# Sixteen expert tiles planned from the counts of six pairs, the rest from all eight

**Profile.** One profiled execution on the slowest core, in us unless ns is written; L12 is line 12 of the kernel. 1 busy time (PEld: TensorE's weight loads), 2 busy tenths in 40 slices (PEclk: granted clock), 3 DMA queues, 4 the chain that ended last, 5 costly groups with the idle time before them and its releaser, 6 DMA issues.

```text
span 489.6 us, 13103 instructions
## 1 busy us (share of the span) xinstructions
PE 421.3 (86%) x3593; PEld 364.7 (74%) x3593; DVE 353.0 (72%) x1509; ACT 247.3 (51%) x696; POOL 180.9 (37%) x235
## 2 busy tenths in 40 slices
PE   0499899999999978999999999678778999999940
PEld 0186677877878757789999998466666889999940
DVE  3447888887888874446989884779884548988844
ACT  1457284563745632207777761555542057777720
POOL 4699500311303112333445452005456314545530
PEclk9979999999999997599999999876776999999995
DMA  7990000000000000032222214101011212222218
GB/s 167 274 208 2 1 1 2 23 7 18 23 1 24 7 18 18 29 77 62 67 74 69 71 52 133 59 1 39 28 43 47 67 50 73 70 65 76 59 49 241
DMA packets 41052, 29.33 MB, mean 60 GB/s; under 512 B 5936, under 2 KB 37456, under 8 KB 41008
## 3 DMA queue, kind: packets, MB, share of 16 engines
q1 hardware_dynamic: 30336, 16.66, 13.3%
q0 software_dynamic: 4544, 9.38, 5.6%
q10 hardware_dynamic: 6128, 2.76, 2.1%
HBM read 16.23 MB, written 12.55 MB: 59 GB/s over the span
## 4 chain that ended last, share of the span: by engine, by line
PE 76%; DVE 10%; ACT 5%; issue 4%; DMA 4%; DVEq 0%; ACTq 0%; POOL 0%; POOLq 0%
PE banks L1595 14%; PE banks L1605 13%; PE banks L431 12%; PE banks L981 3%; PE banks L897 3%; PE banks L973 2%; PE banks L1014 2%; PE banks L1024 2%; DMA x_rows<-in_L_attn_a_x_dram 2%; PE banks L1587 2%; PE banks L915 2%; PE banks L1004 2%; PE banks L933 2%; PE banks L922 2%; PE banks L965 1%
## 5 line engine op out<-in xcount | busy, mean ns | idle before, releaser
L743 POOL DMA_INDIRECT expert_inputs<-ro_rows,ro_slots x64 | 62.4, 976 | 184.0 <-DVE ro_slots L737 169.4
L1574 POOL DMA_INDIRECT expert_results<-ex_y,ex_to x78 | 75.4, 967 | 96.2 <-DVE ex_y L1652 85.1
L1595 PE MATMUL banks<-ex_x_t,ex_w_of_tile 128*128 128x128 f32 x624 | 82.9, 276 | 1.4 <-ACT ex_x_t L1683 1.4
L1605 PE MATMUL banks<-ex_w_of_tile,ex_h 128*128 128x128 f32 x624 | 82.8, 276 | 0.9 <-DVE ex_h L1633 0.9
L1595 PEld LDWEIGHTS banks<-ex_x_t,ex_w_of_tile 128*128 128x128 f32 x624 | 75.9, 192 | 2.4 <-ACT ex_x_t L1683 2.4
L1605 PEld LDWEIGHTS banks<-ex_w_of_tile,ex_h 128*128 128x128 f32 x624 | 75.8, 192 | 1.5 <-issue 1.2
L431 PE MATMUL banks<-const 128*128 128x256 f32 x260 | 67.5, 413 | 0.0
L431 PEld LDWEIGHTS banks<-const 128*128 128x128 f32 x260 | 52.2, 208 | 7.2 <-issue 0.2
L1687 ACT COPY ex_w_of_tile<-w 128x512 f32 x78 | 48.2, 619 | 15.5 <-DVE plan L792 15.5
L1633 DVE TENSOR_SCALAR ex_h<-banks,b 128x128 f32<-128x128 f32 x156 | 46.9, 340 | 4.3 <-PE banks L1595 4.2
L1695 ACT ACTIVATE ex_h<-banks,b 128x128 f32<-128x128 f32 x156 | 48.3, 360 | 2.3 <-PE banks L1595 2.3
(11 more groups left out here) (260 smaller groups left out, 831.0 us busy)
## 6 DMA issues: line engine op xcount, KB each, us to landing
ex_x_in<-expert_inputs SPq DMA_DIRECT2D x78, 65.0 KB
w<-in_L_ffn_W_dram SPq DMA_DIRECT2D x1, 2048.0 KB, 9.7
w<-in_L_ffn_W_dram SPq DMA_DIRECT2D x8, 256.0 KB, 7.2
results<-expert_results SPq DMA_DIRECT2D x6, 256.0 KB, 4.3
expert_results<-ex_y,ex_to POOLq DMA_INDIRECT x78
expert_inputs<-zero_rows SPq DMA_DIRECT2D x2, 520.0 KB, 9.0
expert_inputs<-ro_rows,ro_slots POOLq DMA_INDIRECT x64, 2.4
results<-expert_results SPq DMA_DIRECT2D x2, 512.0 KB, 5.8
```

The lines of the kernel that those rows point to most:

```text
L743: self.nc.gpsimd.indirect_dma_start(rows_out[:, :], bass.IndirectOffsetOnAxis(ap=self.slots[n.k % SETS][:, 2 * u + k:2 * u + k + 1], axis= ...
L1574: nc.gpsimd.indirect_dma_start(rows_out[:, :], bass.IndirectOffsetOnAxis(ap=to[j][:], axis=0), y[j][:], None).then_inc(stored[j], 16)
L1595: mm = pe.matmul(h_ps[j % 2][f // 2][:, P * (f % 2):P * (f % 2) + P], w1[j % GROUP][:, P * f:P * f + P], x_t[j % 2][:], start=True, stop=True)
L1605: mm = pe.matmul(y_ps[j % 2][:, 0:D], h[j % 2][:, f, :], w2[j][:, D * f:D * f + D], start=(f == 0), stop=(f == FB - 1))
```

**Starting point.**

- time, median of 3 runs: 491.69 us (491.54 to 494.53)
- profiled execution: 491.54 us, span 489.6 us
- busy share of the span: PE, DVE, ACT, POOL: 86%, 72%, 51%, 37%
- chain that ended last, by engine: PE, DVE, ACT: 76%, 10%, 5%
- of it the unread products (L431): 12%
- 197 to 220 us (last routing, plan): PE busy, DVE busy, granted clock: 22.29 us, 10.13 us, 0.80
- 371 to 395 us (the same, second time): 23.54 us, 10.22 us, 0.88
- 178 to 197 us (last attention pair): 13.11 us, 10.08 us, 0.79

**Reference program.**

```python
x = x + attn_a(_layernorm(x))          # gated slot attention, 4 heads
x = x + ffn(_layernorm(x))             # mixture of experts
x = x + attn_b(_layernorm(x))          # diagonal complex state space
x = x + ffn(_layernorm(x))             # the same experts again

def ffn(x):
    logits = jnp.einsum('bsd,de->bse', x, router_w) + router_b
    topk_scores, topk_idx = jax.lax.top_k(logits, 2)
    topk_gates = jax.nn.softmax(topk_scores, axis=-1)
    onehot = jax.nn.one_hot(topk_idx, 8, dtype=x.dtype)
    combine = jnp.einsum('bsk,bske->bse', topk_gates, onehot)
    # for every expert: out += combine_e * (relu(x @ W1 + b1) @ W2 + b2),  W1: 128x512, W2: 512x128
```

**Patch.** The plan is made in two parts. The early part uses the counts after six pairs: the number of full tiles of each expert (rounded down), of which the first 16 tiles are planned. It runs on VectorE in the last pair of the attention, and after the seventh pair's places in the state-space layer. The first experts' weights are copied before the last pair's routing, and tiles begin while pairs seven and eight are not yet all scattered. The last pair's logits, marks, places and gates (first time only) and the rest of the plan (both times) go between the results of tiles 0 to 6; its scatter goes before the result scatter of tile 2 (first time) or 0 (second time). The zero tails are all issued by SyncE, between tile loads. The unread products before the tiles are gone (28 and 34 at the tiles' start, and 8 in the first routing). The three first groups of tiles are unrolled, and the tile transposes use one PSUM bank in place of two. The maps of the state-space layer are made in the attention's last pair.

```diff
+SCATTER_AT = 2, 0
+PLAN_AT = 2, 0
+EARLY = 16
+EARLY_GROUPS = EARLY // GROUP - 1
...
+    def early_plan(self, dve):
+        v, m = self.nc.vector, self.m
+        self.rounded(dve, 0.5 / P - 0.5)
+        self.own(dve, v.tensor_tensor_scan(self.tiles_to[:], m.c["ones"][:, 0:E], self.tiles[:], 0.0, ALU.mult, ALU.add))
+        self.own(dve, v.tensor_tensor(self.tiles[:], self.tiles_to[:], self.tiles[:], ALU.subtract))
+        self.own(dve, v.tensor_scalar(self.untaken[:], self.tiles_to[:], float(EARLY), None, ALU.min))
+        self.own(dve, v.scalar_tensor_tensor(self.untaken[:], self.tiles[:], float(EARLY), self.untaken[:],
+                                             ALU.min, ALU.subtract))
+        self.own(dve, v.scalar_tensor_tensor(self.first[:], self.tiles[:], -float(P), m.c["base"], ALU.mult, ALU.add))
+        self.owners(dve, 0, EARLY)
+        self.first_rows(dve, 0, EARLY)
+        v.tensor_copy(m.plan[:, 0:EARLY], self.row[:, 0:EARLY])
+        self.digit_sums(dve, 0, EARLY)
+        self.digits_out(0, EARLY_GROUPS)
...
@@ attention, tensor @@
             if not is_first(n):
                 r.tensor_logits(pe, n.step(-1))
+            if is_last(n):
+                tensor_late(pe, m, s, loads)
...
         over_pairs(body)
+        tensor_late_products(pe, m, s)
         r.tensor_ranks(pe, LAST.step(-1))
         o_transposed(LAST)
+        pe.wait_ge(s.late_act, 5)
         project_out(LAST)
-        tensor_late(pe, m, s, loads)
-        keep_busy(pe, m, e_ps, 4)
-        r.tensor_transposed(pe, LAST)
-        r.tensor_logits(pe, LAST)
-        keep_busy(pe, m, e_ps, 4)
-        r.tensor_ranks(pe, LAST)
-        tensor_late_products(pe, m, s)
...
@@ attention, vector @@
+            if is_last(n):
+                r.early_counts(dve, n.step(-2))
+                r.vector_slots(dve, n.step(-2))
+                r.early_plan(dve)
             mask_b(n)
-            if not is_first(n) and not is_first(n.step(-1)):
+            if not is_last(n) and not is_first(n) and not is_first(n.step(-1)):
                 r.vector_slots(dve, n.step(-2))
...
         r.vector_place(dve, LAST.step(-1))
+        first_weights(dve, LAST)
         residual(LAST)
         r.vector_norm(dve, LAST, s.x1)
         r.vector_normed(dve, LAST)
-        r.vector_choose(dve, LAST)
-        r.vector_place(dve, LAST)
-        r.vector_plan(dve, LAST)
...
@@ attention, scalar @@
             probabilities(n)
+            if is_last(n):
+                scalar_late_maps(nc, act, m, s, loads)
...
+            if is_last(n):
+                scalar_late_copies(nc, act, m, s)
+                first_weights(act, LAST)
             squares(n)
...
@@ experts @@
-    x_ps, h_ps, y_ps = m.bank[0:2], (m.bank[2:4], m.bank[4:6]), m.bank[6:8]
+    x_ps, h_ps, y_ps = (m.bank[0], m.bank[0]), (m.bank[2:4], m.bank[4:6]), m.bank[6:8]
...
+        r.early_planned(sp, last)
+        r.rows_there(sp, last.step(-2))
+        for j in range(GROUP):
+            load(j, 0, j)
+        for q in range(EARLY_GROUPS):
+            group(q)
         r.planned(sp, last)
         r.rows_there(sp, last)
+        r.tails_there(sp, last)
...
-        keep_busy(pe, m, m.bank[4], (28, 34)[turn])
-        pe.wait_ge(late.late_act, 5)
...
+        if turn == 0:
+            r.tensor_transposed(pe, last)
...
+                if turn == 0 and is_tile(q, j, 0):
+                    r.tensor_logits(pe, last)
+                if turn == 0 and is_tile(q, j, 1):
+                    r.tensor_ranks(pe, last)
...
+        def route_after(t):
+            if turn == 0 and t == 0:
+                r.vector_logits(dve, last)
+                r.vector_marks(dve, last)
+            if turn == 0 and t == 1:
+                r.vector_place(dve, last)
+            at = t - PLAN_AT[turn]
+            if at == 0:
+                r.late_counts(dve, last)
+            if at == 1:
+                r.late_owners(dve)
+            if at == 2:
+                r.late_firsts(dve)
+            if at == 3:
+                r.late_rows(dve)
+            if at == 4:
+                r.late_digits(dve)
...
@@ state space, vector @@
         r.vector_place(dve, LAST2.step(-1))
+        r.early_plan(dve)
+        first_weights(dve, LAST2)
         r.vector_choose(dve, LAST2)
         r.vector_place(dve, LAST2)
-        r.vector_plan(dve, LAST2)
```

More of the change, by code:

```diff
@@ L501, in __init__ @@
         self.tiles_to = sb("tiles_up_to", E)
+        self.untaken = sb("minus_taken", E)
+        self.first = sb("first_of_expert", E)
         self.cmp = sb("compare", NTILE, E)
@@ L563, in x_bank, with ranks_bank @@
     def x_bank(self, n):
+        if is_last(n):
+            return self.m.bank[1][:, 256:512]
         return self.m.bank[5][:, 0:256] if n.before else self.m.bank[0][:, 256:512]
     def logits_bank(self, n):
+        if is_last(n):
+            return self.m.bank[1]
         return self.m.bank[6] if n.before else self.bank
+    def ranks_bank(self, n):
+        return self.m.bank[1] if is_last(n) else self.bank
     def scalar_normed(self, act, n):
@@ L711, in vector_ranks @@
         wait(dve, s.rank_ps, n.k + 1)
-        nc.vector.tensor_tensor(self.place[:], self.bank[:, 0:2 * E].rearrange("p (u e) -> p u e", u=2),
+        bank = self.ranks_bank(n)
+        nc.vector.tensor_tensor(self.place[:], bank[:, 0:2 * E].rearrange("p (u e) -> p u e", u=2),
                                 m.next_slot[:].unsqueeze(1).to_broadcast([P, 2, E]), ALU.add).then_inc(s.place, 1)
         wait(dve, s.place, n.k + 1)
-        nc.vector.tensor_tensor(m.next_slot[:], m.next_slot[:], self.bank[:, 2 * E:3 * E], ALU.add).then_inc(s.moved, 1)
+        nc.vector.tensor_tensor(m.next_slot[:], m.next_slot[:], bank[:, 2 * E:3 * E], ALU.add).then_inc(s.moved, 1)
     def vector_slots(self, dve, n):
@@ L745, in gpsimd_scatter, with rows_there, tails_there @@
                     self.rows[n.k % SETS][:, u, k, :], None).then_inc(self.scattered(n), 16)
-    def rows_there(self, eng, last):
+    def rows_there(self, eng, upto):
         for j, scattered in enumerate(self.s.scattered):
-            eng.wait_ge(scattered, 64 * len(range(j, last.k + 1, SETS)))
+            eng.wait_ge(scattered, 64 * len(range(j, upto.k + 1, SETS)))
+    def tails_there(self, eng, last):
         eng.wait_ge(self.s.tails_out, 16 * E * (last.k + 1) // NPAIR)
[L753 to L760, removed]
-        dve.wait_ge(s.moved, last.k + 1)
[L763 to L793, removed]
@@ new lines, in own, with early_counts, rounded @@
+    def own(self, dve, ins):
+        self.plan_steps += 1
+        ins.then_inc(self.s.plan, 1)
+        dve.wait_ge(self.s.plan, self.plan_steps)
+    def early_counts(self, dve, upto):
+        nc, m = self.nc, self.m
+        dve.wait_ge(self.s.moved, upto.k + 1)
+        self.own(dve, nc.vector.tensor_tensor(self.count[:], m.next_slot[:], m.c["base"], ALU.subtract))
+    def rounded(self, dve, shift):
+        v = self.nc.vector
+        self.own(dve, v.tensor_scalar(self.tiles[:], self.count[:], 1.0 / P, shift, ALU.mult, ALU.add))
+        self.own(dve, v.tensor_scalar(self.tiles[:], self.tiles[:], ROUND, None, ALU.add))
+        self.own(dve, v.tensor_scalar(self.tiles[:], self.tiles[:], -ROUND, None, ALU.add))
@@ new lines, in owners, with first_rows @@
+    def owners(self, dve, lo, hi):
+        v, m, by_tile = self.nc.vector, self.m, [P, hi - lo, E]
+        self.own(dve, v.tensor_tensor(self.cmp[:, lo:hi], self.tiles_to[:].unsqueeze(1).to_broadcast(by_tile),
+                                      m.c["tiles"][:, lo:hi].unsqueeze(2).to_broadcast(by_tile), ALU.is_le))
+        self.own(dve, v.tensor_reduce(self.owner[:, lo:hi], self.cmp[:, lo:hi], AX_X, ALU.add))
+    def first_rows(self, dve, lo, hi):
+        v, m, by_tile = self.nc.vector, self.m, [P, hi - lo, E]
+        self.own(dve, v.tensor_tensor(self.cmp[:, lo:hi], self.owner[:, lo:hi].unsqueeze(2).to_broadcast(by_tile),
+                                      m.c["experts"].unsqueeze(1).to_broadcast(by_tile), ALU.is_equal))
+        self.own(dve, v.tensor_tensor(self.cmp[:, lo:hi], self.cmp[:, lo:hi],
+                                      self.first[:].unsqueeze(1).to_broadcast(by_tile), ALU.mult))
+        self.own(dve, v.tensor_reduce(self.row[:, lo:hi], self.cmp[:, lo:hi], AX_X, ALU.add))
+        self.own(dve, v.tensor_tensor(self.row[:, lo:hi], self.row[:, lo:hi], m.c["tile_rows"][:, lo:hi], ALU.add))
@@ new lines, in digit_sums @@
+    def digit_sums(self, dve, lo, hi):
+        v, m = self.nc.vector, self.m
+        self.own(dve, v.scalar_tensor_tensor(self.digits[:, lo:hi], self.owner[:, lo:hi], float(E - 1),
+                                             m.c["digits"][:, lo:hi], ALU.min, ALU.mult))
+        by_group = self.digits[:].rearrange("p (q k) -> p q k", k=GROUP)
+        lo, hi = lo // GROUP, EARLY // GROUP if lo == 0 else NGROUP + 1
+        self.own(dve, v.tensor_reduce(self.four[:, lo:hi], by_group[:, lo:hi], AX_X, ALU.add))
```

(137 more changed lines are left out.)

38 lines of the change are left out of this document (19 added, 19 removed).

**After the run.** The edit saved 3.3% of the run time.

The changed kernel took 476.9 us (median of 4 runs, 473.91 to 479.51) against 492.89 us of the kernel before beside it: a ratio of 0.967, 95% interval 0.959 to 0.975. Taken again in a later comparison it was 476.15 us against 488.94, ratio 0.973 (0.970 to 0.976). The profiled execution has a span of 473.1 us where the kernel before had 489.6.

A forecast was written before the change was run, and what follows sets the result against it. The prediction took the wait behind filler before both tile stages (12.09 and 14.77 us) as the removable time. Its terms, 17 + 12.5 - 8.5 - 5 - 3 = 13 us gained, gave 478.5 us, between 470 and 487.

The forecast's parts named there:

- The wait before the tiles goes: Before both tile stages: filler and the wait behind it vanish, gaining 17 us in the first and 12.5 us in the second.
- The start of the first tile: First stage: the first tile should start near 201 us instead of 220, its eviction waiting for the last pair's norm.
- The early plan delays the attention by 2 us: Attention's tail: an estimated 5 us of early plan before the masking, where VectorE idles 3.29 us; 2 us given with weight copies.
- VectorE gives part of it back: Between tiles: late plan, and first-stage routing, cost about 10 and 6.5 us; less slack, 8.5 and 5 us given back.
- The slack of 1 to 2 us a stage: Steady tiles: VectorE has about 0.27 us to spare per 1.93 us tile, taking 1 to 2 us off each stage's delay.
- The clock: First stage's start: TensorE begins at the lower clock, filler products taking 0.43 us against 0.22 later; 3 us added.
- The way to the other side: Both stages: clock stays low over ten tiles, 1.93 us more each, 38 us in all, about 499 us; slower chance 0.07.

**Why the prediction was right, and which of its terms were off.**

The prediction was 478.5 us, between 470 and 487; measured 476.9 us, and 476.15 us in a second comparison. Forecast 13 us gained; measured 16 us and 12.8 us. "Filler" below means the products that nobody reads, which keep TensorE busy.

The main cause of the gain is that the first tiles no longer wait for the last pair: not for its routing and the plan on VectorE, and not for its scatter, which the loads of the whole stage had waited for. Put back one after the other, the two overlaps undo the gain: with the last pair's routing and the late plan in front of the tiles and the loads still early the kernel took 483.12 us against 476.15 beside it; with the loads also held until all rows and tails were there 495.29 us against 485.21 of the same kernel with early loads, and 489.65 us of the kernel before. So with the plan and the routing back in front the kernel is 7.0 us longer, and with the loads held as well another 10.1 us.

How much of each is the overlap alone is not settled. The 7.0 us compare a run at full clock at the tiles' start with a changed kernel at half; with the changed kernel's clock also kept up by filler the difference is 11.3 us. Of that, an estimated 4 us are TensorE's first tile standing behind filler, and 2.7 us two waits for a tile's load that the changed kernel does not have. Of the 10.1 us an estimated 6.2 us are filler that ran on after the first load had landed (3.2 us in the first stage, 3.0 us in the second), taking 1.8 us from a load to its tile. The kernel before had some of that too: 0.3 us in the first stage and 1.8 us in the second. So part of the gain in the second stage is only that this filler went. Without either overlap the changed kernel was 5.6 us slower than the one before; its longer filler accounts for some 4 us of that by the same estimate, and the rest was not broken down.

Point by point:

- **The wait before the tiles goes.** The prediction counted 17 us in the first stage, the longer attention already taken off, and 12.5 us in the second. From the seventh pair's ranks to the first result product the trace shows 30.55 us before and 10.33 after, and 27.95 and 16.45: 20.2 us, or 18.6 us less the 1.6 us by which the attention grew, and 11.5 us. The mechanism was right. The start of the first tile was misread: the attention's last projection was put at 197.91 us, where the filler began, but it had ended at 196.4. The first tile's transpose ran at 196.06 us and not near 201, and it was then its eviction that waited, as forecast, for the last pair's norm, until 200.17. In the second stage the first tile started at 369.89 us, straight behind the last ranks, 13.6 us earlier after the seventh pair's ranks than before; 11.5 us of that were left at the first result.
- **The early plan delays the attention by 2 us.** It was estimated at 5 us in front of a mask that had stood idle for 3.29 us. Early plan and slots took 5.1 us (184.41 to 189.52), the mask followed without a wait, and the attention grew by 1.6 us. Right.
- **VectorE gives part of it back.** The prediction took 8.5 us for the first stage and 5 us for the second. The stretch from the first to the last result grew by 8.35 us (72.89 to 81.24) and 6.25 us (72.74 to 78.99). That holds a piece of the lower clock: with filler added that kept the clock up the stretches grew by 7.8 and 5.4 us. The terms came out near by two errors that cancel. The work was put at 10 and 6.5 us; run in one piece in front of the tiles it took 8.7 us (3.1 us of routing and 5.6 us of plan) and 5.6 us. The slack of 1 to 2 us a stage, which was to be taken off, was hardly there: 0.9 and 0.2 us. Not all of the growth is a wait for VectorE either. In the whole stretches TensorE waited 5.1 and 3.7 us for VectorE's half of the hidden rows, where it had waited 0.4 us before; for the rest it counted as busy 3.7 and 3.0 us longer. Of this the filler run takes back 1.0 and 1.35 us, and about 1 us in the first stage is TensorE's own share of the last pair's routing, for which the prediction had no term. The remainder was not broken down.
- **The clock.** This term was mis-placed. The prediction charged 3 us for the lower clock to the first stage and nothing to the second. The granted clock was 0.50, which is 1.2 GHz, from 196 to over 204 us in the first stage, and again from 372 to 378 us in the second, where TensorE had waited twice 0.8 us for ScalarE's copies of the first two tiles. Filler in the gaps around the first tile, nine products in the first stage and six in the second, kept 1.00 in both in the profiled execution, and the median fell by 4.3 us to 471.83 us. The traces put 3.8 us to it, 1.7 us in the first stage and 2.1 us in the second; against a second trace of the changed kernel it is 0.75 and 3.15 us. The sum is near the 3 us forecast, which is luck: all of them had been put into one stage, and half or more fell into the other. (The 0.43 and 0.22 us that the prediction gave for a filler product at the two clocks are those of one instruction; a product is two of them.)
- **The way to the other side** needed ten slow tiles in each stage, for 499 us. TensorE was back at 1.00 by 205 us and, in the second stage, by 379 us, after three groups of eight instructions at half speed in each stage. VectorE's delays of 0.3 to 1.2 us a tile did not bring the clock down: it stayed at 1.00 from 208 to 228 us and from 383 to 393 us, with TensorE busy 3.24 of 5 us and 3.08 of 5 us in the worst parts.

On the clock, the Trainium skill, "TensorE: Matmul & The Clock Gate", section "HAM oscillation — how this bites in real kernels", describes a kernel whose TensorE waits for data before each piece of work and then starts it at the lower clock. This case's trace agrees for the first tiles (clock 0.50 at 201 to 203 us, 1.00 there with filler in the waits before); the waits of 0.3 to 1.2 us in the later tiles did not have that effect here.

On the wait for the last scatter, "DMA: Bandwidth & Descriptors" of the Trainium skill, section "Anatomy of one DMA — SWDGE (gpsimd) path", says that the semaphore comes only when the last byte is confirmed in the target memory, and that most of the fixed part of a transfer's time, about 2 us, is that. The trace shows a wait of this kind: SyncE of the kernel before stood 3.9 us for the scatter with its own tails already out, from 212.7 to about 216.6 us, and GpSimd's last scatter instruction had ended at 213.43, some 3.2 us before. How much of the 3.2 us is the confirmation no run here shows.

**What to carry to other kernels.**

A stretch of filler in front of a stage is time that may be won, but find out how many things it waits for: here a plan on VectorE and a scatter with its loads ran side by side, and hiding one leaves the other. Compare also the end of the filler with the landing of what it bridges: 1.8 us of it were simply too long here. Work laid under a loop whose engines are both nearly full comes back almost in full (7.8 and 5.4 us at full clock, of 8.7 and 5.6 us of work); the profit is the waits that it overlaps, not the work. An experiment that adds filler to fill a wait has to be read in the trace, since the filler can outlast the wait (6.2 of 10.1 us here by estimate). When the filler goes, look at the granted clock at the new start of the stage, and put a few products back just there.

**What the runs showed of the hardware.**

- In the profiled execution, six products of filler in three waits of about 1 us each held the granted clock of the second stage's start at 1.00, where it was 0.50 in both traces without them.
- Waits of 0.3 to 1.2 us in every tile, with TensorE busy 3.08 to 4.35 of 5 us, left the granted clock at 1.00 from 208 to 228 us and from 383 to 393 us.
- A zero tail, whose row is a value of the plan that SyncE reads first, cost SyncE 1.1 to 1.2 us from one to the next (eight in 8.7 us): in the chain about 0.43 us for reading the value and 0.33 us for the transfer's own instruction. A tile's first product began 1.8 us after the issue of its load, with TensorE waiting for it. With eight in a row the loads went out 11.9 us after the last slots, with four on each of two queues 8.8 us after them.
- Two executions of one kernel can differ by over 1% with nothing changed, and the mean granted clock goes with it (469.15 us at 0.932 and 475.49 us at 0.914 with filler). In one execution of the kernel with the plan in front the granted clock was 0.50 from 190 to 199 us, and the seventh pair's ranks came at 199.22 us where another had them at 192.37. This is why the stretches of a trace and the medians are read together here.
